# A two-layer vision tower with routed experts: fewer idle products between the layers, and the second biases' sums at another place

### Which function is being tuned?

```python
h = tok(x)                                  # patches @ W + b + position
h = h + retention(layernorm(h))             # layer 0: 3 heads, decay, group norm
h = h + ffn0(layernorm(h))                  # 8 experts, the best one, relu
h = h + rel_attention(layernorm(h))         # layer 1: 12 heads, relative positions
h = h + ffn1(layernorm(h))                  # 4 groups x 8 experts, 2 of 2, gelu

# ffn1, which the change touches
comb = combine_weights(x)                   # [tokens, 32], four entries a token not zero
g = gelu(einsum('nd,edm->nem', x, W1) + b1)
y = einsum('nem,emd->ned', g, W2) + b2      # b2: the second biases
out = einsum('ne,ned->nd', comb, y)         # so comb @ b2 is a sum of its own
```

### What was edited?

Three things. The products of zeros ahead of the second attention's normalization become 20 instead of 44, and the ten ahead of the unit list of the second layer are gone. The transposes and products of the second biases move on TensorE: the transposes ahead of the list's row, the products behind it, both ahead of the first units' indices; TensorE's wait for the biases to be added (`s_hbo`) moves behind the first expert block. On VectorE the running count of choices (`tally`) and the tags made of it move from behind the unit list to ahead of the ranks.

```diff
-WARM_NORM, WARM_SOFTMAX, WARM_GROUPS, WARM_RANKS = (16, 10, 44, 10), 12, (4, 12, 12), (5, 20)
-WARM_LIST = (0, 10)
+WARM_NORM, WARM_SOFTMAX, WARM_GROUPS, WARM_RANKS = (16, 10, 20, 10), 12, (4, 12, 12), (5, 20)
...
                 ne = E[l]
+                if l:
+                    dve.wait_ge(s_mask[1], 1)
+                    step(dve.tensor_tensor_scan(tally[:].rearrange("p t e -> p (t e)"), view(cst("ones"), [[0, NT * 32]]),
+                                                mask_bf[:].rearrange("p t e -> p (t e)"), 0.0, ALU.mult, ALU.add))
+                    dve.scalar_tensor_tensor(out=tags[1][:, :, :, 1], in0=tally[:], scalar=float(NP),
+                                             in1=view(cst("place"), [[1, NT], [0, 32]]), op0=ALU.mult, op1=ALU.add).then_inc(s_mask[1], 1)
                 dve.wait_ge(s_rank, l + 1)
...
                 dve.tensor_tensor(pos[:, :, 0:ne], ps[:, 6, 0:NT * ne].rearrange("p (t e) -> p t e", t=NT), mask_bf[:, :, 0:ne], ALU.mult)
-                if l:
-                    step(dve.tensor_tensor_scan(tally[:].rearrange("p t e -> p (t e)"), view(cst("ones"), [[0, NT * 32]]),
-                                                mask_bf[:].rearrange("p t e -> p (t e)"), 0.0, ALU.mult, ALU.add))
-                    dve.scalar_tensor_tensor(out=tags[1][:, :, :, 1], in0=tally[:], scalar=float(NP),
-                                             in1=view(cst("place"), [[1, NT], [0, 32]]), op0=ALU.mult, op1=ALU.add).then_inc(s_mask[1], 1)
                 dve.wait_ge(s_jrow, l + 1)
...
                 mm(ps[:, 7, 64:64 + ne], ones_bf[0:ne, :], ahead[0:ne, 0:ne]).then_inc(s_begin, 1)
-                keep_warm(3, WARM_LIST[l])
+                if l:
+                    pe.wait_ge(s_weight[1], WEIGHT_STEPS[1])
+                    for t in range(NT):
+                        ins = pe.transpose(ps[0:32, 5 if t < 4 else 4, 128 * (t % 4):128 * (t % 4) + 128], tags[1][:, t, :, 0], ident)
+                    ins.then_inc(s_cbp, 1)
                 pe.wait_ge(s_jcol, l + 1)
                 for c in range(3):
                     ins = mm(ps[0:1, 7, 128 * c:128 * c + 128], job_e[:, c:c + 1], ident_bf[:])
                 ins.then_inc(s_jrow, 1)
+                if l:
+                    pe.wait_ge(s_cbt, 2)
+                    for t in range(NT):
+                        ins = mm(ps[:, 2 + t // 2, D * (t % 2):D * (t % 2) + D], combT[:, 128 * t:128 * t + 128], b2all[:], t % 2 == 0, True)
+                    ins.then_inc(s_cbp, 1)
...
                 slots(0, 0, True)
                 slots(1, 1)
+                more = more_rounds(pe, l)
+                slots(2, 0)
+                turn(0, 0, 0)
                 if l:
-                    pe.wait_ge(s_weight[1], WEIGHT_STEPS[1])
-                    for t in range(NT):
-                        ins = pe.transpose(ps[0:32, 5 if t < 4 else 4, 128 * (t % 4):128 * (t % 4) + 128], tags[1][:, t, :, 0], ident)
-                    ins.then_inc(s_cbp, 1)
-                    pe.wait_ge(s_cbt, 2)
-                    for t in range(NT):
-                        ins = mm(ps[:, 2 + t // 2, D * (t % 2):D * (t % 2) + D], combT[:, 128 * t:128 * t + 128], b2all[:], t % 2 == 0, True)
-                    ins.then_inc(s_cbp, 1)
-                more = more_rounds(pe, l)
+                    pe.wait_ge(s_b1st, 64)
+                first(0, 0, 0)
+                turn(1, 0, 1)
                 if l:
                     pe.wait_ge(s_hbo, 2)
-                    pe.wait_ge(s_b1st, 64)
-                slots(2, 0)
-                turn(0, 0, 0)
-                first(0, 0, 0)
-                turn(1, 0, 1)
                 turn_hidden(0)
```

### What does the profiler show before the change?

One profiled execution on the slowest core, in us unless ns is written; L12 is line 12 of the kernel. 1 busy time (PEld: TensorE's weight loads), 2 busy tenths in 40 slices (PEclk: granted clock), 3 DMA queues, 4 the chain that ended last, 5 costly groups with the idle time before them and its releaser, 6 DMA issues.

```text
span 423.9 us, 9031 instructions
## 1 busy us (share of the span) xinstructions
PE 372.4 (88%) x2918; PEld 240.3 (57%) x2918; DVE 190.3 (45%) x663; ACT 134.0 (32%) x301; POOL 96.1 (23%) x115
## 2 busy tenths in 40 slices
PE   4999786189999989879995489999999999999995
PEld 4766454036666565336652346666666656666664
DVE  5406475623333615077668423343343343434455
ACT  1046313023342214423530223343343343434330
POOL 5300000123330013600002203333233332233300
PEclk9999999559999999969997669999999999999999
DMA  8715977117377107891820115797687796897995
GB/s 260 179 53 107 261 198 269 30 34 191 92 189 213 46 2 163 254 223 56 198 75 1 33 25 159 193 246 192 158 243 216 206 258 181 209 260 192 235 270 134
DMA packets 64803, 68.93 MB, mean 163 GB/s; under 512 B 16269, under 2 KB 53423, under 8 KB 64652
## 3 DMA queue, kind: packets, MB, share of 16 engines
q1 hardware_dynamic: 59052, 59.11, 53.5%
q0 software_dynamic: 3312, 6.68, 5.5%
q10 hardware_dynamic: 2416, 2.85, 2.1%
HBM read 109.75 MB, written 10.33 MB: 283 GB/s over the span
## 4 chain that ended last, share of the span: by engine, by line
PE 73%; DVE 9%; DMA 9%; ACT 2%; issue 2%; DVEq 1%; SPq 1%; POOL 1%; POOLq 0%
PE ps L1272 61%; PE ps L1519 5%; PE ps L1499 3%; DMA w<-in_L_ffn_W 2%; DMA early<-parts 2%; DMA parts<-yw,into 1%; DMA reltab<-early 1%; PE ps L1305 1%; PE ps L1423 1%; DMA rel<-reltab 1%; PE ps L1382 1%; DVEq L366 1%; ACT xT L700 1%; DMA xg<-rows,idx 1%; POOL rel L583 1%
## 5 line engine op out<-in xcount | busy, mean ns | idle before, releaser
L1272 PE MATMUL ps<-kblk,xgT 96*64 96x384 f32 (+1 forms) x576 | 105.3, 509 | 0.9 <-ACT xgT L788 0.9
L1272 PE MATMUL ps<-w,hid 128*64 128x192 f32 x864 | 76.8, 326 | 1.4 <-DMA w<-in_L_ffn_W 0.7
L1272 PEld LDWEIGHTS ps<-w,hid 128*64 128x64 f32 x864 | 61.8, 137 | 21.2 <-issue 12.5
L1272 PEld LDWEIGHTS ps<-kblk,xgT 96*64 96x64 f32 (+1 forms) x576 | 39.0, 141 | 44.3 <-issue 41.6
L794 ACT ACTIVATE act_rows<-ps 128x384 f32<-128x384 f32 x72 | 35.4, 491 | 70.7 <-PE ps L1272 70.7
L634 POOL DMA_INDIRECT parts<-yw,into x31 | 31.6, 1019 | 109.9 <-DVE idx L1147 106.3
L1140 DVE TENSOR_TENSOR sel<-pos,table 128x320 bf16 x80 | 36.2, 493 | 38.9 <-issue 38.8
L627 POOL DMA_INDIRECT xg<-rows,idx x38 | 38.8, 1022 | 52.5 <-DVE idx L1147 43.4
L1272 PE MATMUL ps<-zero_bf 128*128 128x512 bf16 x191 | 48.5, 396 | 0.0
L788 ACT ACTIVATE xgT<-ps 96x256 f32<-96x256 f32 x36 | 13.7, 381 | 77.5 <-PE ps L1499 77.5
L1188 DVE CAST into<-hold 128x1 uint32<-128x1 f32 x34 | 5.2, 154 | 65.8 <-PE ps L1272 65.8
(11 more groups left out here) (209 smaller groups left out, 406.8 us busy)
## 6 DMA issues: line engine op xcount, KB each, us to landing
w<-in_L_ffn_W SPq DMA_DIRECT2D x60, 576.0 KB
kblk<-in_L_ffn_W SPq DMA_DIRECT2D x60, 576.0 KB
kblk<-in_L_ffn_wi SPq DMA_DIRECT2D x20, 576.0 KB
w<-in_L_ffn_wo SPq DMA_DIRECT2D x20, 576.0 KB
reltab<-early ACTq DMA_DIRECT2D x5, 426.0 KB, 5.0
parts<-rel SPq DMA_DIRECT2D x2, 960.0 KB, 6.0
early<-in_patchesT SPq DMA_DIRECT2D x6, 288.0 KB, 3.8
vload<-values SPq DMA_DIRECT2D x3, 432.0 KB
```

The costliest lines, as they stand in the source:

```text
L1272: return pe.matmul(o, a, b, start=start, stop=stop, skip_group_check=True)
```

### How fast was the old version?

| | |
|---|---|
| median of 3 runs | 427.07 us (423.87 to 427.95) |
| the profiled execution's own time | 425.73 us |
| its span in the trace | 423.9 us |
| mean granted clock of TensorE | 0.941 |
| PE busy | 372.4 us (88%) |
| DVE busy | 190.3 us (45%) |
| ACT busy | 134.0 us (32%) |
| POOL busy | 96.1 us (23%) |
| products of zeros (PE, `ps<-zero_bf`) | 191, 48.5 us |

### What was expected?

TensorE's queue was taken to set the end at both places: 5.0 us at the second attention plus 3.7 us in the second layer's experts (4.6 less 0.9) gave 8.7 us, so 418.5 us, range 415 to 422.5.

### Did it help?

The edit saved 2.5% of the run time.

The kernel after took 415.64 us (median of 4 runs, 414.22 to 417.42), the kernel before beside it 426.8 us; the ratio is 0.9749, 95% interval 0.9704 to 0.9795. The profiled executions read 425.73 us before and 416.90 us after, with spans of 423.9 and 415.1 us: 8.8 us less.

A forecast was written before the change was run, and what follows sets the result against it.

The forecast's parts named there:

- The two waits: Entering the second attention and in the second layer's experts, TensorE's queue sets the end; shortening it gains 5.0 and 4.6 us.
- The idle products ahead of the second attention: Before the second attention: twenty of 44 take 4.4 us, end at 146.5; transposes start 5.0 us earlier, all carried.
- The way to the other side: Second attention: clock falls at the transposes, projections up to 12.9 us longer, 431.3 us; slower by over 1% 0.03.
- the biases' products over before the selections: Second layer's experts: second-bias products finish before the selections; first expert product starts near 243.7 instead of 247.85.
- the count as a cost: Ahead of the second layer's unit list: the running count takes back some 0.4 of about 0.9 us gained.
- The additions behind the fourth selection: Second layer's experts: VectorE adds the biases once its fourth selection ends at 242.05, needing 1.3 us and a short copy.
- What is given back at the first expert block: Second layer's first block of sixteen: 5.39 in place of 4.50 us at the lower clock, 0.9 given back.
- The sum: Whole kernel: 5.0 us at the second attention plus 3.7 left at the second layer's experts, 8.7 us.
- The loop and all behind it: Expert loop to the end: paced by TensorE, should keep its pace, so the gain reaches the end.

### Why was the prediction right?

**The two waits, the main cause.** The prediction said that at both places TensorE's queue set the end, and that shortening it there is worth 5.0 and 4.6 us. It is the cause: from the last hidden block of the first layer to the first projection of the second attention the traces show 18.98 us before and 14.08 after (4.90), and from the second router's first addition to the first expert product 29.39 before and 24.96 after (4.43). The rest of the span took 0.5 us back. Each part made alone kept its stretch: with 20 idle products in place of 44 and nothing else changed it was 14.08 us, and the kernel took 422.5 us (ratio 0.992); with the change in the experts alone 24.92 us and 421.6 us (ratio 0.990).

**The idle products ahead of the second attention.** The prediction read 24 of the 44 as pure overrun and set the end of the other 20 at 146.5, beside the first normalized tile. In the trace after they end at 146.07 and the transposes start at 146.16, released by VectorE. From 151.74, where the transposes started before, to 146.5 is 5.2 us and not the 5.0 that was carried; in the traces, counted from the last hidden block, the transposes start 5.1 us earlier, and the first projection 4.9. Twenty is about the right number, as far as 0, 20 and 44 can tell: with none of them the transposes still waited for VectorE, the granted clock was 0.56 in the transposes and 0.50 at the start of the projections, these took 14.69 us for 12.93, and the kernel took 418.4 us where with twenty it takes 415.3 to 415.6. The way to the other side that the prediction named, a clock fallen at the transposes, is real; it did not come at twenty, and at none its price was 2.2 us in the trace, not up to 12.9, because the clock was back within the projections.

**The step that failed: the biases' products over before the selections, and the count as a cost.** The prediction had these products out of the way before the first selection, and took the move of the running count for a price of 0.4 us ahead of the list. Neither held. The products end at 231.24, 0.6 us after the first selection, so they still hold back the first indices, by some 0.5 us. And the count's move is no cost but 1.68 us of the 4.43: with the count put back behind the list, the rest of the change in place, the first expert product came 1.68 us later and the kernel took 417.7 us. ScalarE stores the tags ahead of copying the transposed weights; the count behind the list held the store, the store the copy, the copy the products, and the products the first indices. Moved alone, the count brought 0.3 us in that stretch and nothing measurable in all (426.7 us beside 425.4, ratio 1.002, 0.999 to 1.005). Ahead of the ranks it costs 0.10 us, as VectorE waited 0.53 us for the ranks there.

That the stretch came out close is in part luck. The forecast was 0.5 us up to the list's row and 4.1 us from there to the first expert product; the traces show 0.72 (14.88 us before, 14.16 after) and 3.71 (14.51 and 10.80). The indices held back took some 0.5 us away, and the count that cost less gave 0.2 back. The additions behind the fourth selection, which the prediction took as the limit, were the limit all the same.

**What is given back at the first expert block.** The prediction said 0.9 us, at the lower clock, because TensorE would be emptier ahead of the block. The block took 4.98 us for 4.50, and up to the loop 0.48 us was lost. The 5.39 us of the forecast are those of the first layer's block in the trace before; in the seven later traces, with the same code, that block took 4.55 to 4.80 six times and 5.38 once. The second layer's block varies as well: 4.71 to 5.39 us in the five traces with the biases' products moved, and 4.39, 4.50 and 5.39 in the three without. In the last of these only the count was moved and TensorE's work ahead of the block was that of before, so an emptier TensorE is not needed for the 5.39. Whether it makes the longer block more frequent is not shown.

**The sum.** Forecast 8.7 us; the two traces show 8.8. The loop and all behind it kept their time within what two executions differ by, as forecast (170.41 us before, 170.84 after). The timed gain is more, a ratio of 0.975 (0.970 to 0.980), or 10.7 us of 426.8, and 0.976 (0.973 to 0.979), or 10.0 us of 425.4, in a second timing; the 415.6 us lies in the range near its lower end. Part of it is the spread between executions: the traced one of the kernel after is 1.3 us above the median of its four, and the stretch between the second attention's first projection and the second router took 64.22 us in one trace of that kernel and 62.53 in the other, by when the clock came back. Whether the change also makes the shorter case more frequent is open: the two parts alone multiply to 0.982, 0.978 to 0.986 if the half widths of their intervals, 0.0026 and 0.0031, are added in squares; that just meets that of the whole, and one or two traces of each kernel can't tell. Open too is why 20 idle products alone gained 3.4 us (2.3 to 4.5) in the timed runs where their stretch is 4.9 us shorter in the trace.

### What carries over to other kernels?

Idle products that keep the clock up should end when the real operand arrives, so read both times in the trace and cut the number to meet them: here too many cost their whole overrun on the path (4.9 us), none cost the clock (2.2 us in the trace). When work is moved into a wait, follow what it needs through every engine's own order: here a count on VectorE, worth 0.3 us when it was moved alone, held a store on ScalarE that stood ahead of the copy that the moved products needed. A stretch cut between two instructions of the trace can resolve a few tenths of a microsecond, as the two stretches of the change repeated within 0.1 us where the code in them was the same (0.4 us for the second with its ten idle products), while the timed runs resolve 1 to 2 us.

### What did the runs show of the hardware?

- After a wait the moment at which TensorE's clock returns differs between executions of one kernel. The second layer's first expert block of sixteen products took 4.98 and 5.39 us in two executions of the kernel after, and up to the loop 6.12 and 6.67; among all eight traces that stretch ranges from 5.54 to 6.93. The Trainium skill, "TensorE: Matmul & The Clock Gate", section "What's actually happening", says that the number of products at the lower clock varies from run to run with the state at the kernel's start; the traces show the same variation after a wait inside the kernel.
- ScalarE spent 2.53 us on issuing four transfers (about 0.6 each), and its next activation, on which the normalization hung, waited behind them until 145.25 us.
- The ten idle products ahead of the list took 4.45 us in the trace of before (0.445 each), at a granted clock of 0.50. With only the other idle products cut, nine recorded of them took 3.27 us (0.363 each) at 0.69 and ended at 226.61, before the list's columns at 226.86. The list's row came 0.77 us earlier behind the router, and with the same code the stretch from the router to the first expert product was 0.4 us shorter. So how far idle products overrun depends on the clock that they get.
